# Four columns of records per copy in a scatter dealt out anew among the stages, and one-hots for counting built from 16-bit operands

## What was changed

Three things. `scatter_by_source` now copies four columns at a time to one of two buffers (before: two columns, four buffers); a turn is still eight columns. The 49 turns are dealt out anew: 9, 9, 8 to the RGCN epilogues, 2 to the second normalization, 5 to the tail of the gated layer, 1 to the transposes ahead of the relational projection, which had none, and 15 to that projection (before: 10, 10, 10, 4, 7, 0, 8). And the one-hots for counting are compared in bf16: the keys and a table of 0 to 127, each value four times over, are put down once in bf16, and the one-hots are laid out with the four columns innermost, so that all three tiles of a comparison are 16-bit and contiguous there. TensorE then adds the four columns of keys by one product of 400 columns to a `ps_h` four times as wide, which is summed over the four at the end; the four products for `ps_c` read both operands at a stride of four elements.

```diff
-G2, GROUPS2 = 2, 4
+G2, GROUPS2 = 4, 2
...
+                OKc = OK[:].rearrange("p b j k -> p (b j k)").rearrange("p (b k j) -> p b k j", b=2, j=SG)
...
+                halves = rec[:].rearrange("p b j w -> p (b j w)").bitcast(BF16)
+                OLc = halves[:, 0:2 * P * SG].rearrange("p (b r j) -> p b r j", b=2, j=SG)
+                iotab = halves[:, 2 * P * SG:3 * P * SG].rearrange("p (r j) -> p r j", j=SG)
+                keysb = halves[:, 3 * P * SG:3 * P * SG + 3 * EC].rearrange("p (f c) -> p f c", f=3)
...
-                ps_h = ps(pctx, "ps_h", [P, K])
+                ps_h = ps(pctx, "ps_h", [P, K, SG])
...
+                        v.tensor_copy(iotab, iota[:, 0:P].unsqueeze(2).to_broadcast([P, P, SG]))
+                        v.tensor_copy(keysb[:, 0, :], key_d)
+                        v.tensor_copy(keysb[:, 1, :], key_s)
+                        v.tensor_copy(keysb[:, 2, :], m1[:, 0, :])
...
-                                one_hot_keys(g, b)
-                                nc.vector.tensor_tensor(
-                                    OL[:, b, :, :], m1[:, 0, ds(g * SG, SG)].unsqueeze(2).to_broadcast([P, SG, P]),
-                                    iota[:, 0:P].unsqueeze(1).to_broadcast([P, SG, P]), ALU.is_equal).then_inc(sem("hot"), 1)
+                                for key, to, at in ((0, OKc[:, b, 0:KD, :], iotab[:, 0:KD, :]),
+                                                    (1, OKc[:, b, KD:K, :], iotab[:, KD:K, :]),
+                                                    (2, OLc[:, b, :, :], iotab)):
+                                    last = nc.vector.tensor_tensor(
+                                        to, keysb[:, key, ds(g * SG, SG)].unsqueeze(1).to_broadcast([P, at.shape[1], SG]), at,
+                                        ALU.is_equal)
+                                last.then_inc(sem("hot"), 1)
...
-                        v.tensor_copy(hist[:], ps_h[:]).then_inc(sem("hist"), 1)
+                        v.tensor_reduce(hist[:], ps_h[:], AX.X, ALU.add).then_inc(sem("hist"), 1)
...
+                                t.matmul(ps_h[:], identb[:], OKc[:, b, :, :], start=False, stop=False)
                                 for j in range(SG):
-                                    t.matmul(ps_h[:], identb[:], OK[:, b, j, :], start=False, stop=False)
-                                    last = t.matmul(ps_c[:], OL[:, b, j, :], OK[:, b, j, 0:KD], start=False, stop=False)
+                                    last = t.matmul(ps_c[:], OLc[:, b, :, j], OKc[:, b, 0:KD, j], start=False, stop=False)
...
-        def scatter_by_source(pool, columns):
-            width = G2 * GROUPS2
-            first, last = columns[0] // width, columns[1] // width
+        def scatter_by_source(pool, turns):
+            first, last = turns
...
-                    cols = ds(i * width + g * G2, G2)
+                    cols = ds((i * GROUPS2 + g) * G2, G2)
...
-                            scatter_by_source(pool, (240, 272))
+                            scatter_by_source(pool, (26, 28))
...
-                                scatter_by_source(pool, (l * 80, (l + 1) * 80))
+                                scatter_by_source(pool, ((0, 9), (9, 18), (18, 26))[l])
...
-                            scatter_by_source(pool, (272, 328))
+                            scatter_by_source(pool, (28, 33))
...
+                        @block.gpsimd
+                        def _(pool):
+                            scatter_by_source(pool, (33, 34))
...
-                            scatter_by_source(pool, (328, EC))
+                            scatter_by_source(pool, (34, EC // (G2 * GROUPS2)))
```

More of the change, by code:

```diff
@@ L258, in sort_edges @@
                 OK = sb(ctx, "OK", [P, 2, SG, K], BF16)
-                OL = sb(ctx, "OL", [P, 2, SG, P], BF16)
+                OKc = OK[:].rearrange("p b j k -> p (b j k)").rearrange("p (b k j) -> p b k j", b=2, j=SG)
                 prod = sb(ctx, "prod", [P, 2, SG, K])
@@ L434, in _ @@
                         t = nc.tensor
-                        t.matmul(ps_h[:], zerob[:], identb[:, 0:K], start=True, stop=False)
+                        none = identb[:, 0:K].unsqueeze(2).to_broadcast([P, K, SG])
+                        t.matmul(ps_h[:], zerob[:], none, start=True, stop=False)
                         t.matmul(ps_c[:], zerob[:], identb[:, 0:KD], start=True, stop=False)
@@ L439, in _ @@
                                 pe.wait_ge(sem("hot"), i * 2 + b + 1)
+                                t.matmul(ps_h[:], identb[:], OKc[:, b, :, :], start=False, stop=False)
                                 for j in range(SG):
-                                    t.matmul(ps_h[:], identb[:], OK[:, b, j, :], start=False, stop=False)
-                                    last = t.matmul(ps_c[:], OL[:, b, j, :], OK[:, b, j, 0:KD], start=False, stop=False)
+                                    last = t.matmul(ps_c[:], OLc[:, b, :, j], OKc[:, b, 0:KD, j], start=False, stop=False)
                                 last.then_inc(sem("counted"), 1)
-                        t.matmul(ps_h[:], zerob[:], identb[:, 0:K], start=False, stop=True)
+                        t.matmul(ps_h[:], zerob[:], none, start=False, stop=True)
                         t.matmul(ps_c[:], zerob[:], identb[:, 0:KD], start=False, stop=True).then_inc(sem("totals"), 1)
```

## What the kernel has to compute

```python
edge_index = jnp.stack([src, dst])                 # dst ascending
h = jnp.maximum(_layernorm(x), 0.0)
x = x + _L0_gnn_ref(h, edge_index, edge_type_3, edge_attr_32, ...)   # 3 RGCN layers, mean per relation and dst
h = jnp.maximum(_layernorm(x), 0.0)
x = x + _L1_gnn_ref(h, edge_index, edge_attr_64, ...)                # gated messages, summed at dst
h = jnp.maximum(_layernorm(x), 0.0)
x = x + _L2_gnn_ref(h, ..., edge_index, edge_type_8)                 # relational attention, summed at dst
h = jnp.maximum(_layernorm(x), 0.0)
x = x + _L3_gnn_ref(h, edge_index, edge_weight, ...)                 # distance attention, summed at src
```

## Baseline

| | |
|---|---|
| time, median of 3 | 5619.74 us (5614.66 to 5621.45) |
| the profiled execution: its time, its span | 5616.11 us, 5614.3 us |
| busy: PE, PEld, DVE, ACT, POOL | 75%, 62%, 56%, 54%, 62% |
| counting, first one-hot to last product | 80.04 to 194.46 us |
| indirect stores of records sorted by source | 392, 381.3 us busy |

### One profiled run, no edit

How to read it: one execution, slowest core, us unless ns; L and a number is a source line. 1 busy time by engine, 2 the same in 40 slices (tenths; PEclk the granted TensorE clock), 3 DMA queues, 4 the chain that set the end, 5 groups by cost and what they waited for, 6 DMA issues and landing times. The chain is left out here.

```text
span 5614.3 us, 117598 instructions
## 1 busy us (share of the span) xinstructions
PE 4221.9 (75%) x23471; PEld 3476.0 (62%) x23472; DVE 3131.7 (56%) x8623; ACT 3003.8 (54%) x9494; POOL 3468.7 (62%) x3947
## 2 busy tenths in 40 slices
PE   2499997788885888858887646666597888839886
PEld 2267775677774767647666535655476666627665
DVE  5555555555544555446555455554424777755665
ACT  0145453666634777537776145554224666527775
POOL 0046565677756777667776667776354777507775
PEclk9799998999997999979999857666798888867887
DMA  6533334654533444424445046776133433464444
GB/s 119 99 108 124 123 124 106 125 132 130 126 46 92 117 119 118 69 61 119 118 119 99 1 151 204 207 208 135 42 125 120 106 106 104 78 67 107 109 109 100
DMA packets 591257, 627.54 MB, mean 112 GB/s; under 512 B 318446, under 2 KB 485252, under 8 KB 591108
## 3 DMA queue, kind: packets, MB, share of 16 engines
q0 software_dynamic: 163840, 423.87, 29.2%
q1 hardware_dynamic: 368164, 190.45, 14.2%
q10 hardware_dynamic: 59104, 11.80, 1.2%
HBM read 481.69 MB, written 143.24 MB: 111 GB/s over the span
## 5 line engine op out<-in xcount | busy, mean ns | idle before, releaser
L845 POOL DMA_INDIRECT G<-h_dram,idx x1872 | 1779.7, 951 | 607.6 <-issue 402.7
L931 PE MATMUL ps_e<-nnw,attT 128*128 128x256 f32 x2808 | 913.8, 409 | 223.9 <-DMA attT<-attT_dram 95.3
L938 PEld LDWEIGHTS ps_a<-hotm,msg 128*128 128x128 f32 x5616 | 867.9, 200 | 333.0 <-issue 149.1
L938 PE MATMUL ps_a<-hotm,msg 128*128 128x128 f32 x5616 | 907.0, 286 | 191.8 <-DVE arena L1004 189.4
L831 ACT ACTIVATE dist<-iota,meta 128x128 f32<-128x128 f32 x2340 | 923.1, 395 | 186.7 <-ACTq L226 114.2
L837 ACT ACTIVATE hotm<-dist,ones 128x128 f32<-128x128 f32 x2292 | 890.3, 388 | 193.8 <-PE ps_a L1156 190.9
L1004 DVE TENSOR_TENSOR arena<-ps_a,arena 128x256 f32 x1404 | 586.5, 418 | 308.3 <-issue 191.2
L639 POOL DMA_INDIRECT rec_dram<-rec,pos x392 | 380.6, 971 | 554.0 <-ACT rec L515 487.1
L931 PEld LDWEIGHTS ps_e<-nnw,attT 128*128 128x128 f32 x2808 | 448.5, 200 | 295.9 <-DVE prodm L997 129.2
L845 POOL DMA_INDIRECT arena<-rel_dram,idx x468 | 453.5, 969 | 241.8 <-issue 91.6
L1156 PE MATMUL ps_a<-hotm,msg 128*128 128x128 f32 x1872 | 399.7, 383 | 247.9 <-DVE arena L1193 201.9
(11 more groups left out here) (274 smaller groups left out, 7535.5 us busy)
## 6 DMA issues: line engine op xcount, KB each, us to landing
gate<-rec_dram SPq DMA_DIRECT2D x156, 384.0 KB, 3.4
G<-h_dram,idx POOLq DMA_INDIRECT x1872
rel_dram<-stage SPq DMA_DIRECT2D x25, 1040.0 KB, 4.8
attT<-attT_dram SPq DMA_DIRECT2D x104, 144.0 KB, 2.6
rec_dram<-empty SPq DMA_DIRECT2D x1, 11242.0 KB, 71.1
at<-edge_attr SPq DMA_DIRECT2D x98, 112.0 KB
rec_dram<-empty SPq DMA_DIRECT2D x75, 146.0 KB, 6.9
h_dram<-hs SPq DMA_DIRECT2D x75, 128.0 KB, 1.7
```

What stands on the lines that cost most here:

```text
L845: pool.indirect_dma_start(G[:, n % width, :], None, table, bass.IndirectOffsetOnAxis(ap=idx[:, which, n:n + 1], axis=0)).then_inc(sem(f"sw ...
L931: t.matmul(ps_e[s % BANKS][:], attT[:, s // HU, s % HU, :], nnw[:], start=True, stop=True).then_inc(sem("ew"), 1)
L938: last = t.matmul(ps_a[s % BANKS][:, h, :], msg[:, s % RING, h * P:(h + 1) * P], hot[:, s, :], start=True, stop=True)
```

## A guess before measuring

VectorE's comparisons were taken to bound counting, and GpSimd's scatter to end stages alone. Counting's 45 us plus the scatter's 132 us made 177 us, so 5443 us, range 5415 to 5490.

## On the chip

Run time went down by 3.0%.

The kernel took 5449.7 us (median of 8 runs; before 5620.4), a ratio of 0.9698 with a 95% interval of 0.9687 to 0.9708: 3.0% or 171 us faster. It was forecast at 5443 us, in a range of 5415 to 5490. The profiled execution took 5457.2 us, its span is 5455.4 us.

What follows compares the result with a forecast made beforehand.

Steps and rivals of the forecast that it cites:

- GpSimd alone held the stages: Scatter: GpSimd ends the stages alone; in the first epilogue ScalarE is done at 1692 us, GpSimd at 1721.
- Four columns per copy shorten a turn from 13.3 to 11.8 us: Scatter on GpSimd: four columns per copy make 5.9 us instead of 6.65, so a turn costs 11.8 us instead of 13.3.
- The feared waits for stores of only one copy earlier: Scatter, two buffers: stores landing 15 us after issue would lengthen projection and epilogues, to about 5680 us; slower 0.02.
- The scatter's sum, 132 us: Scatter: three epilogues lose 26, 27 and 36 us, first normalization and gated tail 21 and 22; together 132 us.
- bound by VectorE: Third RGCN epilogue: with 8 turns for 10 it loses 36 us and is then bound by VectorE.
- taking off only the distance between the two ends: Normalization and gated tail: they drop to their other engines, 21 and 22 us less.
- The turns given to the projection are hidden: Relational projection: its 15 turns take 177 of its 188 us.
- the comparisons halve: Counting on VectorE: 16-bit comparisons halve, elements cost 0.47 us, a group 0.7 us instead of 1.17; if not, 5488 us.
- the sum, 45 us: Counting: 98 groups at 0.7 us instead of 1.17 us each, worth 45 us.
- below its old 0.7 us: Counting on TensorE: with five products instead of eight it stays below its present 0.7 us per group.
- the total of 177 us: Whole kernel: 45 us from counting plus 132 us from the scatter, 177 us, so 5443 us.

## Review

### Why the prediction was right

**GpSimd alone held the stages.** The scatter of the records sorted by source runs on GpSimd in turns of eight columns. The prediction read from the ends of the stages that GpSimd issued its last indirect store 21 to 36 us after every other engine had finished, and took each microsecond off GpSimd's share as one off the kernel. That is the main cause of the result: of the 171 us, 142 came with the whole change to the scatter while counting was kept at its old pace by 32-bit operands (ratio 0.9747). The two halves show it from both sides: the new division of the turns alone gave 97 us (ratio 0.9828), four columns per copy alone 64 us (0.9886), each within 3 us of what was computed before its run. They don't add up to 161, mostly because in the second normalization and the gated tail the division alone already lets VectorE end last. The average over the span, GpSimd busy 62%, showed none of it.

**Four columns per copy shorten a turn from 13.3 to 11.8 us.** Confirmed, 11.75 us. A copy with its wait costs about 1.1 us whether two or four columns follow it; four columns take 5.87 us with one copy and 6.65 with two. Of the 98 x 0.78 = 76 us saved over all copies, 64 showed with the width alone: the eight turns beside the relational projection, 12 us, were hidden before. The feared waits for stores of only one copy earlier never came.

**The scatter's sum, 132 us, was too small.** By the stage lengths of the two traces it was 146 us, by the ratio above 142. The step that was off is where GpSimd's work ends. The prediction took its last store for the end, with a fixed way out after it. The traces have about 1.4 us more and then a `DRAIN` on GpSimd, an instruction of the sequencer that closes the stage and that the timeline leaves out, and the other engines leave only when it is over. Its length goes with the stores issued in the stage: 6.6 us for 80, 5.9 for 72, 5.3 for 64, 4.6 for 56, 3.3 for 40, 2.7 for 32, 1.4 for 16 and 0.7 for 8, wherever these numbers of stores occur in the eight profiles, so 0.65 us for each turn. (Beside the projection, 120 stores left only 0.7 to 1.0 us; what the `DRAIN` waits for isn't shown.) In the first epilogue of the kernel before (shortest, median and longest in ns, then first and last start in us):

```profile
L1015 POOLq DRAIN  x1: 6593/6593/6593, 1722.5 to 1722.5; - x1
```

in the third of the kernel after, between VectorE's last operation and the next stage's first, which are lines of the timeline:

```profile
3103.33 0.42 DVE L1096 TENSOR_TENSOR X<-X,hn 128x256 f32 x1
L1025 POOLq DRAIN  x1: 5287/5287/5287, 3100.4 to 3100.4; - x1
3106.98 1.28 ACT L780 ACT_TABLE_LOAD   x1 [10.63 <-PEq L186]
```

So the third epilogue wasn't bound by VectorE, as forecast: VectorE ended at 3103.8 us and the `DRAIN` at 3105.7. It lost 40.9 us instead of 36, and each of the first two 28 instead of 26 and 27, since a turn less takes its 0.65 us with it. In the second normalization and the gated tail VectorE does end last now. The way out, from the last operation of any engine to the next stage's first, shrank there from 5.5 to 2.0 and from 7.0 to 1.0 us, which the prediction, taking off only the distance between the two ends, had left out.

**The turns given to the projection are hidden.** Right: GpSimd's last store there ends at 4083.5 us, VectorE at 4095.8. It was not certain: with turns still of 13.3 us, 15 of them outlasted the projection and made it 10.4 us longer.

**Counting: the comparisons halve.** The prediction took the element time of VectorE's comparisons to halve, because a 16-bit copy took half the time of a 32-bit subtraction; that is an inference from one operation to another, and it held. From the tiles of 300 and 512 elements, an element cost 1.00 ns before (468 and 680 ns) and 0.48 after (315 and 417 ns). The 912 elements of a group with their three fixed parts take 0.68 us where nothing stops them, against 1.16. The Trainium skill (VectorE: DVE Perf Modes, Rules for kernel authors) gives two-operand operations on dense 16-bit data twice the rate, and the traces agree: the tile of 512 went from 680 to 417 ns, and back to 719 ns when the same operands were kept as 32-bit words in the same layout. With those words the whole stage was back at 114.7 us and the kernel at 5478.

**Counting: the sum, 45 us, was too large.** It was 27 us by the traces; with counting as the only change the kernel was 19 us faster, in an interval of 12 to 25. The step that failed was to divide the stage's time by the slower engine, VectorE's 0.7 us. With two buffers, each group of one-hots can begin only when the products of the group before the last are done, and the loop of VectorE 0.77, hand-over 0.06, TensorE 0.78, hand-over 0.16 takes 1.77 us for two groups. TensorE's part didn't shrink either, where the prediction had put it below its old 0.7 us: its five products take 0.78 us from the first one's start to the last one's end, the eight took 0.77. A third buffer brought the stage from 87.6 to 67.8 us, 0.69 us per group, which is the rate that the prediction had used. Before the change the loop was hidden, but barely: with VectorE's 1.23 us from a group's first start to its last end and the same hand-overs it comes to 2.2 us, an estimate, against the 2.3 us that VectorE alone took for two groups.

The two errors are of opposite sign (+18 in counting, -14 in the scatter by the traces), so that the total of 177 us came so near to the 171 measured is in part luck. Some microseconds more lie in the relational attention, which no part of the change touches: 776.7 and 770.7 us in two profiles of the kernel after, 765.1 before. Why it differs is open.

### What to carry to other kernels

Where engines leave a stage together, list for each stage when each engine's last operation ends; work of the one that ends alone is worth its full time there, and can be moved for nothing to a stage in which that engine ends early. Take what follows the last operation into account too: where GpSimd's indirect stores came last in an epilogue, a normalization or the gated tail, it was 5.5 us up to the next stage after 32 stores and 9.3 after 80. An engine whose last operation ends first can so still hold the stage. When a producer in a two-buffer loop becomes as fast as its consumer, add up the round trip, and try a third buffer before a still faster instruction: it took 20 us off here after the 16-bit operands had taken 27.

### What the runs showed of the hardware

A stage that ends with indirect stores from GpSimd is not over with their issue: about 1.4 us later a `DRAIN` follows on GpSimd, 0.7 us long after 8 stores and 6.6 us after 80, the same to 0.01 us with two and with four columns per copy.

TensorE changed its level without the granted clock telling it. In the counting stage (90 to 150 us) the rows give a granted clock of 1.00 in all eight profiles. In the kernel with a third buffer, the product of 400 columns is recorded at 514 ns and the next product starts 0.31 us later, 1.3 columns per ns and so near the lower level of 1.2 GHz, up to the group at 94.3 us; from the next one on it is 0.36 and then 0.34 us and the next product starts 0.18 us later, 2.2 columns per ns and so near the level of 2.4 GHz, for the rest of the stage:

```profile
94.31 0.51 PE L458 MATMUL ps_h<-rec,identb 128*128 128x400 bf16 x1
...
94.62 0.47 PE L460 MATMUL ps_c<-rec 128*128 128x75 bf16 x4
...
94.99 0.36 PE L458 MATMUL ps_h<-OK,identb 128*128 128x400 bf16 x1
...
95.18 0.45 PE L460 MATMUL ps_c<-OK,rec 128*128 128x75 bf16 x4
...
95.68 0.34 PE L458 MATMUL ps_h<-OK,identb 128*128 128x400 bf16 x1
```

Ahead of the rise TensorE had worked without a gap since 88.9 us, a group every 0.68 us. In the kernel after it idles 0.30 us in every second group, its product stays at a mean of 514 ns, and the next product starts 0.31 us later in all 98 groups. Whether the gaps of the two-buffer loop kept it at the lower level, and so made the loop longer still, isn't shown: no run tested it. The third buffer's gain doesn't rest on the rise, since its groups came every 0.68 us on both sides of it.
